# An attention and mixture-of-experts layer: h and the residual sum formed in PSUM, normalised rows made by ScalarE, a later place for their turns, and the router cut into smaller pieces

### What is the reference?

```python
mod = (silu(c) @ wmod)                      # per batch: sa, ca, ga, sb, cb, gb
h = layernorm(x) * (1 + ca) + sa
x = x + ga * attention(h)                   # 16 heads of 128, 4 kv heads, rope, q and k normalised,
                                            # tanh cap 50, window of 128 each side, softmax, @ wo
h = layernorm(x) * (1 + cb) + sb
w = router(h)                               # 8 weights per row, from logits h @ Wr
x = x + gb * sum_e w[:, e] * (silu(h @ Wg[e]) * (h @ Wu[e])) @ Wd[e]   # experts 0, 1 with low-rank additions
```

### What does the change do?

- `modulate` writes h back into its PSUM bank, and `h_head` and `h_tail` read it there; the SBUF tensor `hf` is gone. The product of gate and y is written back into PSUM and the residual added from there, both at the start of slot 2; the statistics follow later in the slot.
- `norm_rows` and `second_rows` are two ScalarE activations each, x * rstd + shift, with shift = -mean * rstd from GpSimd. Only batch 0 keeps the VectorE form.
- The turn of h goes from the middle of slot 2 to its end, ahead of `out_proj`; the turn of h2 from slot 5 to 6, the logits from 6 to 7.
- The router's 5 stages for each 512 rows become 13 pieces, one per slot for the first groups.
- The remainders of the first expert's first two weight parts are formed by VectorE. Of the last expert, the final additions of the first three row groups are made by GpSimd.
- The first x goes to the head of the SyncE queue, ident to ScalarE's; the first weight block is rounded by VectorE; two opening slots run before the second modulation matmuls.

```diff
-SLOT_ROUTE = {ROUTE_FROM[g] + at: (g, n) for g in range(LATE) for n, at in enumerate((0, 2, 4, 5, 6))}
-LATE_ROUTE = {NEXT + 1: [0], NEXT + 2: [1, 2, 3, 4]}
+SLOT_ROUTE = {ROUTE_FROM[g] + at: [(g, n)] for g in range(LATE - 1) for n, at in enumerate((0, 2, 3, 5, 6, 7, 8, 9, 10, 11, 12, 13, 14))}
+LATE_ROUTE = {2 * NEXT + 3: [0], 2 * NEXT + 4: [1, 2], 2 * NEXT + 5: [3, 4], 2 * NEXT + 6: [5, 6, 7], 2 * NEXT + 7: [8, 9, 10, 11, 12]}
+LATE_ROUTE_EXP = {NEXT + 2: 0, NEXT + 3: 1}
...
         here = [("o", s - 2)] if live(s - 2) else []
+        here += [("r", b, r) for b, r in turns_of(s)]
         here += [("h", s // SLOTS + 1)] if turns_h(s) else []
-        here += [("r", b, r) for b, r in turns_of(s)]
-        here += [("h2", second(s, 5))] if second(s, 5) is not None else []
-        here += [("l", second(s, 6))] if second(s, 6) is not None else []
+        here += [("h2", second(s, 6))] if second(s, 6) is not None else []
+        here += [("l", second(s, 7))] if second(s, 7) is not None else []
...
 # SyncE
+            sp.dma_start(x_all[:, 0:TT, :], a["x"][:, 0:TT, :]).then_inc(x_in[0], 16)
             sp.dma_start(wmod_sb[:, :, 0:2 * E], a["wmod"][:, :, 0:2 * E]).then_inc(wmod_in[0], 16)
...
 # TensorE, slot
-                if turns_h(s):
-                    turn_h(s // SLOTS + 1)
                 if live(s - 1):
                     weighted(s - 1, 0)
...
                 for bb, r in turns[1:]:
                     turn_rows(bb, r)
+                if turns_h(s):
+                    turn_h(s // SLOTS + 1)
...
 # TensorE, opening
-            keep_busy(8)
+            keep_busy(12)
...
-            keep_busy(3)
             turn_h(0)
-            keep_busy(8)
+            keep_busy(6)
             slot(FIRST)
+            keep_busy(4)
+            slot(FIRST + 1)
             pe.wait_ge(wmod_in[1], 16)
...
-            pe.wait_ge(mod_ready, 2)
-            for s in range(FIRST + 1, LAST + 1):
+            for s in range(FIRST + 2, LAST + 1):
...
 # ScalarE
                 act.wait_ge(h_turned, b + 1)
-                if b:
-                    act.wait_ge(h_split, b)
                 for k in range(KT):
-                    act.activation(hf[:, k, :], ps_turn[:, bank, k * S:(k + 1) * S], ACT.Identity,
+                    part_of = ps_turn[:, bank, k * S:(k + 1) * S]
+                    act.activation(part_of, part_of, ACT.Identity,
                                    bias=modc[:, b, k:k + 1], scale=modc[:, b, 2 + k:3 + k]).then_inc(h_mod, 1)
+
+            def norm_rows(b):
+
+                act.wait_ge(ln_rstd, b + 1)
+                act.wait_ge(h_turned, b)
+                if b > 2:
+                    act.wait_ge(h2_turned, b - 2)
+                for t in range(TT):
+                    act.activation(xn[:, t, :], x_all[:, TT * b + t, :], ACT.Identity,
+                                   bias=shift[:, t:t + 1], scale=rstd[:, t:t + 1]).then_inc(ln_done, 1)
...
 # ScalarE, slot, behind the turned rows
+                if s % SLOTS == 1 and 0 <= s < ALL - SLOTS:
+                    norm_rows(s // SLOTS + 1)
+                if (b2 := second(s, 4)) is not None:
+                    second_rows(b2)
+                if turns_h(s):
+                    modulate(s // SLOTS + 1)
+                    h_head(s // SLOTS + 1)
+                if (b2 := second(s, 6)) is not None:
+                    modulate2(b2)
...
 # VectorE
             def h_tail(b):
                 dve.wait_ge(h_hi_done, b + 1)
-                dve.tensor_tensor(h_lo[:], hf[:], h_hi[:], ALU.subtract).then_inc(h_split, 1)
+                dve.tensor_tensor(h_lo[:].rearrange("p k s -> p (k s)"), ps_turn[:, bank_of(("h", b)), :],
+                                  h_hi[:].rearrange("p k s -> p (k s)"), ALU.subtract).then_inc(h_split, 1)
...
-                dve.tensor_tensor(ygated[:], ps_y[:].rearrange("p (t e) -> p t e", t=TT), ga, ALU.mult).then_inc(y_gated, 1)
+                y, xb = ps_y[:].rearrange("p (t e) -> p t e", t=TT), x_all[:, TT * b:TT * b + TT, :]
+                dve.tensor_tensor(y, y, ga, ALU.mult).then_inc(y_gated, 1)
                 dve.wait_ge(y_gated, b + 1)
-                xb = x_all[:, TT * b:TT * b + TT, :]
-                dve.tensor_tensor(xb, xb, ygated[:], ALU.add).then_inc(x_updated, 1)
+                dve.tensor_tensor(xb, y, xb, ALU.add).then_inc(x_updated, 1)
...
+            def split_first(m3):
+
+                sl = slice(2 * m3, 2 * m3 + 2)
+                dve.wait_ge(we_hi_done, m3 + 1)
+                dve.tensor_tensor(we_lo[0][:, sl, :], raw_e[:, 0, sl, :], we_hi[0][:, sl, :], ALU.subtract).then_inc(we_first, 1)
...
 # VectorE, accumulate, last expert
-                        dve.scalar_tensor_tensor(part[:, t, :], src, w, gates_b[:, 2 * n + half, :], ALU.mult, ALU.mult).then_inc(acc_done, 1)
-                        dve.wait_ge(acc_done, 2 * d + t + 1)
-                        dve.tensor_tensor(acc[n][:, at_t, :], acc[n][:, at_t, :], part[:, t, :], ALU.add).then_inc(final_add, 1)
+                        dve.scalar_tensor_tensor(part[:, half, t, :], src, w, gates_b[:, 2 * n + half, :], ALU.mult, ALU.mult).then_inc(acc_done, 1)
+                        if n == LATE:
+                            dve.wait_ge(acc_done, 2 * d + t + 1)
+                            dve.tensor_tensor(acc[n][:, at_t, :], acc[n][:, at_t, :], part[:, half, t, :], ALU.add).then_inc(last_add, 1)
...
 # VectorE, slot
                 if i == 2 and 1 <= b <= B:
-                    gate_y(b - 1)
+                    residual(b - 1)
...
                 for bb, p in pending:
                     inverse(bb, p)
+                for g, piece in SLOT_ROUTE.get(s, ()):
+                    route(g, piece)
                 if live(s - 1):
                     normalise(s - 1, 1)
...
-                if i == 1 and 0 <= b < B - 1:
-                    norm_rows(b + 1)
-                if (b2 := second(s, 4)) is not None:
-                    second_rows(b2)
...
 # GpSimd
+                pool.tensor_tensor(minus[:], mv[:, :, 0], powers[:, 16:16 + TT], ALU.mult).then_inc(ln_minus, 1)
+                pool.tensor_tensor(rstd[:], veps[:], powers[:, 4:4 + TT], ALU.pow).then_inc(ln_pow, 1)
+                pool.wait_ge(ln_minus, b)
+                pool.wait_ge(ln_pow, b)
+                pool.tensor_tensor(shift[:], minus[:], rstd[:], ALU.mult).then_inc(ln_rstd, 1)
...
+            def last_part(n):
+
+                for half in range(2):
+                    d = 2 * (len(TILES) - 4 + n) + half
+                    sl = slice(2 * half, 2 * half + 2)
+                    pool.wait_ge(acc_done, 2 * d + 2)
+                    pool.wait_ge(base_done, 2 * n + half + 1)
+                    pool.tensor_tensor(acc[n][:, sl, :], acc[n][:, sl, :], part[:, half], ALU.add).then_inc(final_add, 1)
```

More of the change, by code:

```diff
@@ L80 @@
 ROUTE_FROM = {g: 16 * g + 24 for g in range(LATE)}
-SLOT_ROUTE = {ROUTE_FROM[g] + at: (g, n) for g in range(LATE) for n, at in enumerate((0, 2, 4, 5, 6))}
-SLOT_ROUTE_EXP = {ROUTE_FROM[g] + at: (g, n) for g in range(LATE) for n, at in enumerate((1, 3))}
-LATE_ROUTE = {NEXT + 1: [0], NEXT + 2: [1, 2, 3, 4]}
+SLOT_ROUTE = {ROUTE_FROM[g] + at: [(g, n)] for g in range(LATE - 1) for n, at in enumerate((0, 2, 3, 5, 6, 7, 8, 9, 10, 11, 12, 13, 14))}
+SLOT_ROUTE_EXP = {ROUTE_FROM[g] + at: (g, n) for g in range(LATE) for n, at in enumerate((1, 3 if g == LATE - 1 else 4))}
+SLOT_ROUTE |= {ROUTE_FROM[LATE - 1] + at: [(LATE - 1, n) for n in pieces] for at, pieces in
+               {0: (0,), 2: (1, 2), 4: (3, 4), 5: (5, 6), 6: (7, 8), 7: (9, 10), 8: (11, 12)}.items()}
+LATE_ROUTE = {2 * NEXT + 3: [0], 2 * NEXT + 4: [1, 2], 2 * NEXT + 5: [3, 4], 2 * NEXT + 6: [5, 6, 7], 2 * NEXT + 7: [8, 9, 10, 11, 12]}
+LATE_ROUTE_EXP = {NEXT + 2: 0, NEXT + 3: 1}
 LOW_STEPS = {NEXT + 1: [0, 1], NEXT + 2: [2], NEXT + 4: [3], NEXT + 5: [4, 5]}
@@ L203, in build @@
         ident = sb("ident", [P, P])
-        powers = sb("powers", [P, 16])
+        powers = sb("powers", [P, 18])
         mv2 = sb("mv2", [P, NT, 2])
@@ L218, in build @@
         mv = sb("mv", [P, TT, 2])
-        veps = sb("veps", [P, TT])
-        rstd = sb("rstd", [P, TT])
+        first = sb("first", [P, 4, TT])
+        veps, rstd, minus, shift = (first[:, n, :] for n in range(4))
+        shift2 = sb("shift2", [P, NT])
         ssq = sb("ssq", [P, 2, 4])
@@ L267, in build @@
         h_lo = sb("h_lo", [P, KT, S], F32R)
-        hf_at = at[0]
-        hf = sb("hf", [P, KT, S])
+        cs_at = at[0]
         cs = sb("cs", [P, TT, 2, D])
+        at[0] += 4 * 2 * E
         raw_at = at[0]
@@ L290, in build @@
         mid_lo = place("mid_lo", [P, 2, 2, 2 * S], F32R, sq_at)
-        acc = [place(f"acc{n}", [P, 4, E], F32, offset) for n, offset in enumerate((hf_at, qT_at, qT_at + 4 * 4 * E, k_at[1]))]
+        acc = [place(f"acc{n}", [P, 4, E], F32, offset) for n, offset in enumerate((cs_at, qT_at, qT_at + 4 * 4 * E, k_at[1]))]
```

(112 more changed lines are left out.)

64 lines of the change are left out of this document (27 added, 37 removed).

### Where does the old version spend its time?

The page is one execution under the profiler, slowest core; times in us unless marked ns, Lnnn a source line. Parts: engine busy times, 40 slices in busy tenths (PEclk is TensorE's granted clock), DMA queues, the critical chain, the costliest instruction groups (busy, mean ns, idle before and its releaser), DMA issues. The chain is left out here.

```text
span 854.8 us, 14160 instructions
## 1 busy us (share of the span) xinstructions
PE 807.0 (94%) x5118; PEld 712.3 (83%) x5118; DVE 583.0 (68%) x1193; ACT 388.6 (45%) x599; POOL 403.8 (47%) x525
## 2 busy tenths in 40 slices
PE   8889999999999899998899999899999999999997
PEld 7678988888888788887797898789878888888886
DVE  4688677478578867668868748776786454545577
ACT  3565655455554455555455556453323333323321
POOL 2787676567467557566647747310010100101380
PEclk8999999999999999999999999999999999999999
DMA  8200000000000000000000000020401101100002
GB/s 323 88 26 8 25 26 1 2 7 1 1 8 2 1 1 7 1 2 6 1 2 7 2 1 1 1 75 2 124 0 38 38 2 38 38 1 1 1 1 99
DMA packets 8019, 21.48 MB, mean 25 GB/s; under 512 B 1544, under 2 KB 4232, under 8 KB 7824
## 3 DMA queue, kind: packets, MB, share of 16 engines
q1 hardware_dynamic: 7376, 20.31, 7.0%
q10 hardware_dynamic: 576, 0.28, 0.1%
HBM read 18.47 MB, written 2.11 MB: 24 GB/s over the span
## 5 line engine op out<-in xcount | busy, mean ns | idle before, releaser
L581 PE MATMUL ps_o<-vaug,probs 128*128 128x129 f32 x1024 | 136.3, 276 | 9.6 <-DVE o_rows L1061 7.5
L581 PEld LDWEIGHTS ps_o<-vaug,probs 128*128 128x128 f32 x1024 | 127.9, 191 | 20.0 <-issue 13.2
L1349 POOL TENSOR_TENSOR root<-ssq,powers 128x4 f32<-128x4 f32 x80 | 83.3, 1041 | 100.6 <-DVE ssq L1029 100.6
L839 ACT ACTIVATE ps_s<-ps_s 128x1024 f32<-128x1024 f32 x64 | 64.5, 1008 | 123.9 <-PE ps_s L477 123.9
L1380 POOL TENSOR_TENSOR we_lo<-raw_e,we_hi 128x512 fp32r<-128x512 f32 x24 | 30.7, 1303 | 183.2 <-ACT we_hi L881 183.2
L1057 DVE RECIPROCAL rden<-ps_o 128x2 f32<-128x2 f32 x128 | 21.6, 169 | 136.7 <-PE ps_o L581 136.2
L1360 POOL TENSOR_TENSOR prod<-prod 128x512 f32<-128x512 f32 x80 | 102.9, 1287 | 0.0
L1032 DVE TENSOR_TENSOR prod<-ps_proj,cs 128x1024 f32<-128x1024 f32 x80 | 97.1, 1214 | 0.0
L1365 POOL TENSOR_TENSOR rows<-prod,rnorm 128x512 f32<-128x512 f32 x80 | 89.3, 1117 | 14.5 <-issue 7.8
L475 PE MATMUL ps_proj<-w_hi,h_hi 128*128 128x512 f32 x192 | 83.5, 435 | 9.6 <-DVE h_lo L1016 8.8
L477 PE MATMUL ps_proj<-w_hi,h_lo 128*128 128x512 f32 x192 | 75.8, 395 | 0.0
(11 more groups left out here) (172 smaller groups left out, 2161.0 us busy)
## 6 DMA issues: line engine op xcount, KB each, us to landing
raw_e<-in_we SPq DMA_DIRECT2D x8, 768.0 KB, 4.2
raw_p<-in_wqkv SPq DMA_DIRECT2D x6, 512.0 KB, 7.6
raw_e<-in_wo SPq DMA_DIRECT2D x4, 512.0 KB, 12.4
x_all<-in_x SPq DMA_DIRECT2D x1, 1792.0 KB, 7.6
out<-acc SPq DMA_DIRECT2D x3, 512.0 KB, 2.6
x_all<-in_wmod SPq DMA_DIRECT2D x1, 1024.0 KB, 10.0
gates_a<-gate_rows_dram SPq DMA_DIRECT2D x8, 128.0 KB, 2.9
gates_b<-gate_rows_dram SPq DMA_DIRECT2D x1, 1024.0 KB, 8.0
```

The costliest lines, as they stand in the source:

```text
L581: mm = pe.matmul(ps_o[:, h * (D + 1):(h + 1) * (D + 1)], probs[:, s % 2, at:at + P], vaug[b % 2][:, k, i // 2, :], start=(h == 0 and k == ...
L839: act.activation(ps_s[:], ps_s[:], ACT.Tanh).then_inc(tanh_done, 1)
L1349: pool.tensor_tensor(root[:, n % 2, :], ssq[:, n % 2, :], powers[:, 0:4], ALU.pow).then_inc(root_ready, 1)
```

### How long did it take before?

| | before |
|---|---|
| median of 3 runs | 857.5 us |
| profiled execution: its own time, its span | 857.05 us, 854.8 us |
| TensorE busy | 807.0 us (94%) |
| VectorE busy | 583.0 us (68%) |
| GpSimd busy | 403.8 us (47%) |
| ScalarE busy | 388.6 us (45%) |

### What was expected?

TensorE, busy 807.0 of 854.8 us, was taken to bound the kernel. Terms 17 + 2 + 1.5 + 1.2 + 1.5 = 23.2 us, taken as 22 off 857.5, gave 835.5 us, range 828 to 846.

### What happened to the run time?

New time over old: 0.9607, so faster.

| | before | after |
|---|---|---|
| median | 857.48 us (4 runs, 856.58 to 857.96) | 823.07 us (4 runs, 821.60 to 827.02) |
| ratio | | 0.9607, 95% interval 0.9573 to 0.9641 |
| profiled execution: its own time, its span | 857.05 us, 854.8 us | 822.77 us, 821.0 us |
| TensorE busy | 807.0 us (94%) | 800.3 us (97%) |
| VectorE / ScalarE / GpSimd busy | 583.0 / 388.6 / 403.8 us | 551.9 / 404.1 / 414.8 us |

What follows compares the result with a forecast made beforehand.

Steps and rivals of the forecast that it cites:

- The forecast for the attention: Attention, 60 to 540 us: 17 of 24.6 us of TensorE waits come back, and 2 of 3.5 us for we_lo.
- That the change can only win TensorE's idle time, 47.8 us: Whole kernel: TensorE idle 11.2 us in the first 60 us, 28.6 in the attention, 2.5 in the experts, 4.9 at the end.
- That VectorE's two normalisations take 2.31 us, twice for each batch: Attention: VectorE's two row normalisations take 2.31 us together, twice per batch; VectorE is late in some slots.
- That the residual, put ahead of the attention rows, keeps a part of the waits: Attention, slot 2: o_rows keeps part of its 7.1 us wait behind the residual, and h_lo a little of its 8.8.
- That the 5.1 us of waiting for the bank of the second row turn go with h2's later turn: Attention: h2 and the logits follow a slot later, when their bank is long free; that wait was 5.1 us.
- The router: Expert part: the last router block delays mid by 2.5 us; thinner pieces return 1.5 us.
- The end: End of the kernel: four of eight additions of 0.42 us go to GpSimd, 1.2 us back.
- The opening: Start of the kernel: x and powers come earlier, winning 1.5 us.
- The counter-case: Each batch's first projection stalls 4 us more, 8 times, ending near 866 us; chance of slower 0.04.

### Why the gain was larger than predicted

The prediction found the right limit, TensorE's idle time, and the right places, and it forecast a gain. The forecast was too small: 22 us against 34.4 measured. The main cause of the outcome: in the attention, what TensorE needs from VectorE now comes in time. From the first scores to the last out_proj the kernel takes 531.8 us in place of 564.5. Undone one at a time, three changes to VectorE's queue cost 26 us of that: 10.4 with the residual added from SBUF and behind the turns, some 9.0 with the normalised rows on VectorE, 6.7 with the router in blocks. The order of the turns cost less: 6.4 with h2's turn and the logits a slot earlier, and some 1.0 with h through SBUF and its early turn.

- **The forecast for the attention: this step failed.** TensorE waited there 24.6 us for h_lo, o_rows, the bank of the second row turn and xn, and the prediction took 17 of them back, and 2 of the 3.5 us of waiting for the first expert's weights, 19 in sum. 32.6 came. Two errors lie in it. First, waits were assumed to stay for o_rows and h_lo because the residual was put at the head of slot 2; of the named 24.6 us only 3.3 stayed (2.5 for o_rows, 0.8 for one turn), so 21.3 went, and the 2.0 of waiting for the weights came as forecast. Second, each microsecond of a wait was counted as one microsecond of time.
- **That the change can only win TensorE's idle time, 47.8 us: too narrow a ceiling.** The waits that went from the attention (60 to 540 us), 23.3 us, were worth 32.6. Two reasons for the difference are seen in the rows. Matmuls of 512 columns start every 0.23 us and are booked with 0.39 each, and behind a wait the second starts 0.31 us after the first, so a stop costs some 0.24 us more than its booked wait (an estimate from these rows); with 22 stops fewer that is 5.3 us. And before, TensorE waited 3.5 us for the first expert's weights and then ran partly at 1.2 GHz (granted clock 0.63), so that twelve matmuls took 4.45 us; after, behind a wait of 1.5 us, the same twelve took 2.91, which is 1.5 us more won. The 2.5 us that are left were not traced. Single parts show the same: with only h2's turn put back, 5.2 us of waiting cost 6.4; with only the residual put back, the waits grew by 7.3 us and the attention by 10.4, 1.5 of it the clock again.
- **That VectorE's two normalisations take 2.31 us, twice for each batch: the size holds for the second rows only.** The first rows took 0.8 us. The slow ones ran beside `prod` and `rows`, GpSimd's multiplications of 128x512 elements. The prediction did not ask why the same operation had two durations, and so did not see that the residual's addition, 1.43 us beside `prod`, would fall to 0.69 us. Its new place is beside `prod` only once in eight times, and with one operand in PSUM it takes 0.69 us there too.
- **That the residual, put ahead of the attention rows, keeps a part of the waits: the opposite.** Its new place is the part with the largest single effect, because the old one held up h_lo, the remainder of h that the next projection needs: with only the residual put back, 6.6 of the 8.8 us of waits for h_lo return, against 1.3 with only h's own path put back.
- **That the 5.1 us of waiting for the bank of the second row turn go with h2's later turn: right.** With h2's turn alone put back the wait is 5.2 us again.
- **The router** was counted only for its last group, 1.5 us; the expert part gave 2.4. What the first groups cost in the attention, 69.6 against 66.7 us in two batches, was not looked at; putting the blocks back costs 3.4 us in each of two batches.
- **The end**, forecast at 1.2 us, gave 0.6.
- **The opening had the wrong sign**: 1.5 us forecast, 1.8 lost by the first scores. The first projection does come earlier, at 11.6 to 13.3 us in the six traces with this opening against 14.5 before, but the modulation matmuls now stand behind a slot that waits for GpSimd's rows, and the first scores come at 38.0 to 41.6 us against 36.2. With the modulation ahead of that slot they come at 35.3 us and the kernel takes 820.2 us, 2.8 less.
- **The counter-case**, stalls of the first projection by longer queues of ScalarE and GpSimd, did not come up: TensorE has no idle time from 100 to 500 us.

Open is how the residual's 10.4 us divide between its place in the queue and its faster addition, and what the cutting of the router gave beside its earlier place.

### What carries over to other kernels?

Where one engine is 94% busy and its waits name a helper engine, the sum of those waits is not a ceiling of what their removal brings: here 23 us of waits were worth 33, and each of the five parts cost more than the waits it put back. Look at the granted clock behind the longest waits, and in the stretch where a comparison starts. Compare the min, median and max of a line before moving it: an operation that takes three times as long in some places may be held up by a neighbour; here another engine, another neighbour or an operand in PSUM avoided it. Look for a helper's work that is not urgent (a statistic, an addition to a running sum, a block of small operations) ahead of what the busy engine waits for: of what such work cost here, the place in the queue is a part that its length does not show.

### What did the runs show of the hardware?

- VectorE's normalisation of 128x256 took 0.40 us alone and some 1.2 us beside GpSimd's `prod` and `rows` (2.30 to 2.37 us for a pair), its 128x512 addition from SBUF 0.69 and 1.43. The same addition with one operand in PSUM took 0.690 to 0.692 us in all eight instances, one of them beside `prod`, a subtraction with one operand in PSUM 0.659 to 0.692 us in all 64, at least 52 of them beside `prod`, and ScalarE's normalisation 0.585 to 0.603 us in all sixteen.
- GpSimd's `root` (4 elements, 1.0 us in the trace) did not slow VectorE: the normalisations beside it took 0.40 to 0.46 us. The Trainium skill, "SBUF — State Buffer", section "Who interferes with whom", has the lock held for the whole instruction. For `root` this trace does not show that: a normalisation that started 0.11 us after it, at 322.40 us, took 0.40 us and ended 0.56 us before it. The measurement decides here.
- Behind waits of 2.94 and 3.45 us TensorE ran partly at 1.2 GHz, and twelve matmuls of 512 columns took 4.45 us; behind a wait of 1.51 us the granted clock stayed at 1.00 and they took 2.91.
- The opening varied with the granted clock from execution to execution. With the same opening instructions the first scores came at 37.99 us in the kernel after (granted clock 1.00, 1.00, 0.69 and 0.97 in the first four stretches of 10 us) and at 41.61 us in the kernel with the rows back on VectorE (0.89, 0.77, 0.74, 0.75), whose first slot of scores was then 1.1 us longer. With the modulation matmuls in front the four runs lay within 0.6 us, against 5.4 us for the kernel after.
